# Twelve heads projected among the last attention units, and feed-forward turns in the gate banks

### What does this kernel compute?

```python
# N = 256 latents of width 512 attend to 4096 context rows, 16 heads of 32
q, k, v = fq_sym(q), fq_sym(k), fq_sym(v)          # 8-bit rounding; v has one scale per channel
attn = fq_unsigned(softmax(q @ k.T))
x = x + (attn @ v) @ Wp + bp                       # the output projection
x = x + mla(layernorm(x)) @ W_O                    # 16 heads of 128, with rope
h = act_quant(layernorm(x))
t = silu(h @ ternary(w_gate).T) * (h @ ternary(w_up).T)     # 256 x 2048
x = x + act_quant(fwht(t)) @ ternary(w_down).T     # ternary: round(w / mean|w|), clipped to -1..1
```

### What was edited?

The products of the first three groups of four heads (twelve of sixteen) with Wp, and the turns and stores ahead of them, move into steps 27 to 32 of the loop, one group's product at a place; VectorE adds their sum to the residual in steps 31 and 33. After the loop one group is left. GpSimd scales Wp and adds the bias to the residual, in VectorE's place, and x, Wp and the bias are loaded two heads earlier. In the feed-forward the turns use banks 0 and 1 and the Hadamard products 2 and 3, where the gates were, and wait for the silu of those banks and no longer for the multiplied gates; the store of the turned blocks has a buffer of its own. The down products move to banks 4 and 5. ScalarE scales two pieces of the down weights ahead of the silu table load and the others later, and VectorE clips and rounds two of the four pieces, which GpSimd did.

```diff
@@ -211,9 +211,11 @@
         xr = at(o_vb, [QT, D])
-        bp_sb = at(o_ctx + 79872, [D])
+        bp_sb = at(o_qt + 4 * (G - 1) * N, [D])
         assert off <= o_ctx + 79872 and o_ctx + 81920 == o_skb
-        oTx = at(o_skb + 14336, [G, N])
+        oTx = at(o_skb + 14336, [N])
+
+        oTx_first = at(o_qt, [G - 1, N])
         xn2 = at(o_skb + 18432, [QT, D])
@@ -233,7 +235,7 @@
         junk = at(rest + 15872, [WCH])
-        uT = at(rest + 19968, [2, 4, P])
+        uT = at(o_tail + 32768, [2, 4, P])
         tiT = at(rest, [IB, N], BF16)
@@ -338,6 +341,7 @@
         SLOT_END = UNITS + 3
+        FIRST_OUT = UNITS - 5
 
@@ -449,11 +453,9 @@
                     sp.dma_start(skb[:, n % RING], src.partition_broadcast(P)).then_inc(ld_skb[n % RING], 16)
-                if h == H - 2:
+                if h == H - 4:
 
                     sp.wait_ge(vproj, STEPS * G)
-                    sp.wait_ge(vtr, NCH * G)
-                    sp.wait_ge(vint, NCH * G)
                     sp.dma_start(xr, x.rearrange("(t p) d -> p t d", p=P)).then_inc(ld_xr, 16)
@@ -665,6 +667,25 @@
 
+            def turn_first(t):
+                free(7)
+                pe.wait_ge(pvu, QT * (H - HG))
+                for g in range(G - 1):
+                    last = pe.transpose(ps[:, 7, g * P:(g + 1) * P], o_all[:, t, g * P:(g + 1) * P], id32[:, :])
+                last.then_inc(oxt, 1)
+                read[7] = (oxe, t + 1)
+
+            def project_first(t, groups):
+                for g in groups:
+                    pe.wait_ge(wpp, g + 1)
+                    if g == 0:
+                        free(7)
+                    last = pe.matmul(ps[:, 7, :], oTx_first[:, g, t * P:(t + 1) * P], wp_sb[:, g, :],
+                                     start=(g == 0), stop=(g == G - 2))
+                if g == G - 2:
+                    last.then_inc(oxp, 1)
+                    read[7] = (xpart, t + 1)
+
             for s in range(UNITS + 2):
@@ -689,6 +710,10 @@
                     scores(s, 2)
+                if s == FIRST_OUT + 2:
+                    project_first(0, [0])
+                elif s in (FIRST_OUT + 3, FIRST_OUT + 5):
+                    project_first((s - FIRST_OUT - 3) // 2, [2])
                 for g, j, bank in steps[1:2] if s == 0 else []:
@@ -699,6 +724,10 @@
                     scores(s, 3)
+                if s in (FIRST_OUT, FIRST_OUT + 1):
+                    turn_first(s - FIRST_OUT)
+                elif s in (FIRST_OUT + 2, FIRST_OUT + 4):
+                    project_first((s - FIRST_OUT) // 2 - 1, [1] if s == FIRST_OUT + 2 else [0])
                 for g, j, bank in steps[2:] if s == 0 else []:
@@ -719,19 +748,16 @@
                     turn_values(group, 1)
-
-            for t in range(QT):
-                pe.wait_ge(pvu, UNITS)
-                for g in range(G):
-                    last = pe.transpose(ps[:, t, g * P:(g + 1) * P], o_all[:, t, g * P:(g + 1) * P], id32[:, :])
-                last.then_inc(oxt, 1)
-            pe.wait_ge(wpp, G)
-            for t in range(QT):
-                pe.wait_ge(oxe, t + 1)
-                for g in range(G):
-                    last = pe.matmul(ps[:, 2 + t, :], oTx[:, g, t * P:(t + 1) * P], wp_sb[:, g, :],
-                                     start=(g == 0), stop=(g == G - 1))
-                last.then_inc(oxp, 1)
+                if s == FIRST_OUT + 4:
+                    project_first(1, [1])
+
+            for t in range(QT):
+                pe.wait_ge(pvu, UNITS - QT + t + 1)
+                pe.transpose(ps[:, t, 0:P], o_all[:, t, D - P:D], id32[:, :]).then_inc(oxt, 1)
+            for t in range(QT):
+                pe.wait_ge(oxe, QT + t + 1)
+                pe.matmul(ps[:, 2 + t, :], oTx[:, t * P:(t + 1) * P], wp_sb[:, G - 1, :],
+                          start=True, stop=True).then_inc(oxp, 1)
             for t in range(QT):
@@ -861,20 +887,21 @@
                 else:
-                    pe.wait_ge(gd, 7 + n)
+                    pe.wait_ge(ga, 7 + n)
                 for b in range(4):
 
-                    last = pe.matmul(ps[:, 6 + n % 2, b // 2 * N:(b // 2 + 1) * N], uT[:, n % 2, b, :],
+                    last = pe.matmul(ps[:, 2 + n % 2, b // 2 * N:(b // 2 + 1) * N], uT[:, n % 2, b, :],
                                      had_sb[:, b % 2 * P:(b % 2 + 2) * P], start=(b % 2 == 0), stop=(b % 2 == 1))
                 last.then_inc(hp, 1)
 
             def down(t):
                 if t == 0:
-                    pe.wait_ge(wdr, 4)
+                    pe.wait_ge(wdv, 2)
+                    pe.wait_ge(wdr, 2)
                 for b in range(IB):
                     if b % 8 == 0:
                         pe.wait_ge(*((tid, 1) if t and b else (tie, 2 * t + b // 8 + 1)))
-                    last = pe.matmul(ps[:, 2 + t, :], tiT[:, b, t * P:(t + 1) * P],
+                    last = pe.matmul(ps[:, 4 + t, :], tiT[:, b, t * P:(t + 1) * P],
                                      wdb[b // 4][:, (b % 4) * D:(b % 4 + 1) * D], start=(b == 0), stop=(b == IB - 1))
@@ -895,10 +922,10 @@
                     else:
-                        pe.wait_ge(gd, 5 + n)
+                        pe.wait_ge(ga, 5 + n)
                     for b in range(4):
                         a = ((n % 4) * 4 + b) * P
-                        last = pe.transpose(ps[:, 4 + n % 2, b * P:(b + 1) * P], tt[1][:, t, a:a + P], id32[:, :])
+                        last = pe.transpose(ps[:, n % 2, b * P:(b + 1) * P], tt[1][:, t, a:a + P], id32[:, :])
                     last.then_inc(ut, 1)
@@ -1116,14 +1143,10 @@
 
-            def prepare_output():
-
-                dve.wait_ge(ld_wp, 32)
-                dve.wait_ge(ld_xr, 16)
-                for g in range(G):
-                    dve.tensor_scalar(wp_sb[:, g, :], wp_sb[:, g, :], sv[:, g:g + 1], None, ALU.mult).then_inc(wpp, 1)
-                for t in range(QT):
-                    dve.tensor_tensor(xr[:, t, :], xr[:, t, :], bp_sb, ALU.add).then_inc(xrb, 1)
+            def add_first(t):
+                dve.wait_ge(oxp, t + 1)
+                dve.wait_ge(xrb, t + 1)
+                dve.tensor_tensor(xr[:, t, :], xr[:, t, :], ps[:, 7, :], ALU.add).then_inc(xpart, 1)
 
@@ -1140,6 +1163,8 @@
                     scale_values(group)
+                if s == FIRST_OUT + 4:
+                    add_first(0)
                 if now:
@@ -1167,15 +1192,15 @@
                     out_scale((s - 2) // 2)
-                if s == UNITS + 1:
-                    prepare_output()
+                if s == FIRST_OUT + 6:
+                    add_first(1)
             dve.wait_ge(tp, NCH * UNITS)
             dve.memset(ones, 1.0).then_inc(ones_s, 1)
             dve.memset(magic[:, :], MAGIC).then_inc(ones_s, 1)
 
             def residual(t):
-                dve.wait_ge(oxp, t + 1)
-                dve.wait_ge(xrb, QT)
+                dve.wait_ge(oxp, QT + t + 1)
+                dve.wait_ge(xpart, QT)
                 return dve.tensor_tensor(x1[:, t, :], ps[:, 2 + t, :], xr[:, t, :], ALU.add)
@@ -1295,6 +1320,14 @@
 
+            for k in range(2):
+                dve.wait_ge(wdch, k + 1)
+                dve.tensor_scalar(wd32[k], wd32[k], MAGIC + 1.0, MAGIC - 1.0, ALU.min, ALU.max).then_inc(wdclip, 1)
+            for k in range(2):
+                dve.wait_ge(wdclip, k + 1)
+                dve.wait_ge(tern, 24)
+                dve.tensor_scalar(wdb[k], wd32[k], -MAGIC, None, ALU.add).then_inc(wdv, 1)
+
             def gated(n):
@@ -1353,14 +1386,20 @@
 
-
-            pool.wait_ge(wum, 1)
-            for k in range(4):
+            pool.wait_ge(ld_wp, 32)
+            pool.wait_ge(ld_xr, 16)
+            for g in range(G):
+                pool.tensor_scalar(wp_sb[:, g, :], wp_sb[:, g, :], sv[:, g:g + 1], 0.0, ALU.mult, ALU.add).then_inc(wpp, 1)
+            for t in range(QT):
+                pool.tensor_tensor(xr[:, t, :], xr[:, t, :], bp_sb, ALU.add).then_inc(xrb, 1)
+
+
+            pool.wait_ge(wdv, 2)
+            for k in (2, 3):
                 pool.wait_ge(wdch, k + 1)
                 pool.tensor_scalar(wd32[k], wd32[k], MAGIC + 1.0, MAGIC - 1.0, ALU.min, ALU.max).then_inc(wdclip, 1)
-            for k in range(4):
                 pool.wait_ge(wdclip, k + 1)
-                pool.wait_ge(tern, 3 * (KC + (3 if k < 2 else 4)))
+                pool.wait_ge(tern, 24)
                 pool.tensor_scalar(wdb[k], wd32[k], 1.0, -MAGIC, ALU.mult, ALU.add).then_inc(wdr, 1)
@@ -1475,6 +1514,11 @@
                     store_keys(STEPS - 1)
+            def store_first(t):
+                act.wait_ge(oxt, t + 1)
+                act.activation(oTx_first[:, :, t * P:(t + 1) * P],
+                               ps[:, 7, 0:(G - 1) * P].rearrange("p (k a) -> p k a", k=G - 1), ACT.Copy).then_inc(oxe, 1)
+
             for s in range(UNITS + 2):
@@ -1502,11 +1546,12 @@
                     store_values(group, 1)
-
-            for t in range(QT):
-                act.wait_ge(oxt, t + 1)
```

(24 more changed lines are left out.)

### Where does the old version spend its time?

The page is one execution under the profiler, slowest core; times in us unless marked ns, Lnnn a source line. Parts: engine busy times, 40 slices in busy tenths (PEclk is TensorE's granted clock), DMA queues, the critical chain, the costliest instruction groups (busy, mean ns, idle before and its releaser), DMA issues. The chain is left out here.

```text
span 608.8 us, 10686 instructions
## 1 busy us (share of the span) xinstructions
PE 544.0 (89%) x4318; PEld 345.0 (57%) x4318; DVE 450.4 (74%) x846; ACT 364.3 (60%) x426; POOL 38.2 (6%) x30
## 2 busy tenths in 40 slices
PE   2999999998999899989987868799997999966696
PEld 1444555544566566656655555688883566532383
DVE  2599999956899999989997963112663885973974
ACT  4625566446899889989987982102126374737343
POOL 0300000002000200020020000000000000007200
PEclk9999999999999999999987988799999999996999
DMA  9623200052354344435552896000606605100000
GB/s 323 235 71 112 95 1 1 0 191 103 105 205 145 140 139 140 161 118 168 176 174 94 295 426 269 1 0 1 276 1 273 291 2 208 57 12 1 1 1 35
DMA packets 18897, 76.81 MB, mean 126 GB/s; under 512 B 1952, under 2 KB 3104, under 8 KB 16800
## 3 DMA queue, kind: packets, MB, share of 16 engines
q1 hardware_dynamic: 18848, 76.13, 34.8%
HBM read 75.34 MB, written 0.79 MB: 125 GB/s over the span
## 5 line engine op out<-in xcount | busy, mean ns | idle before, releaser
L1063 DVE CUSTOM_DVE_ANT_0 arena<-ps,arena 128x1024 f32<-128x1024 f32 x128 | 152.3, 1220 | 15.9 <-issue 9.1
L1436 ACT ACTIVATE arena<-arena,small 128x4096 int16<-128x4096 f32 x32 | 121.5, 3798 | 2.9 <-DVE small L1076 2.8
L576 PE MATMUL ps<-arena 128*128 128x512 f16 x384 | 100.1, 380 | 0.0
L617 PE MATMUL ps<-small,arena 128*128 128x128 bf16 x1024 | 83.6, 229 | 9.9 <-DVE arena L1083 4.8
L542 PE MATMUL ps<-arena 128*128 128x512 f16 x384 | 85.2, 379 | 1.2 <-DVE arena L994 1.2
L617 PEld LDWEIGHTS ps<-small,arena 128*128 128x128 bf16 x1024 | 62.9, 102 | 19.0 <-issue 6.5
L754 PE MATMUL ps<-arena 128*128 128x256 f32 (+1 forms) x288 | 70.0, 403 | 0.7 <-ACT arena L1513 0.7
L1443 ACT ACTIVATE arena<-ps 128x512 int32<-128x512 int32 x96 | 56.9, 592 | 20.8 <-PE ps L617 20.5
L754 PEld LDWEIGHTS ps<-arena 128*128 128x128 f32 x288 | 56.7, 197 | 12.2 <-issue 3.3
L542 PEld LDWEIGHTS ps<-arena 128*128 128x128 f16 x384 | 37.2, 98 | 43.6 <-issue 1.5
L633 PEld LDWEIGHTS ps<-arena 128*128 128x128 f16 x1024 | 42.8, 97 | 29.2 <-issue 4.5
(11 more groups left out here) (156 smaller groups left out, 745.6 us busy)
## 6 DMA issues: line engine op xcount, KB each, us to landing
arena<-key_scales SPq DMA_DIRECT2D x64, 512.0 KB, 4.8
arena<-in_ctxT SPq DMA_DIRECT2D x8, 1024.0 KB, 5.5
arena<-in_wg SPq DMA_DIRECT2D x1, 4096.0 KB, 12.0
arena<-in_wo SPq DMA_DIRECT2D x1, 4096.0 KB, 12.0
arena<-in_wu SPq DMA_DIRECT2D x1, 4096.0 KB, 22.0
arena<-in_wd SPq DMA_DIRECT2D x4, 1024.0 KB, 5.9
arena<-in_wuq SPq DMA_DIRECT2D x1, 3072.0 KB, 25.0
arena<-in_wkr SPq DMA_DIRECT2D x1, 2048.0 KB, 13.8
```

Source lines behind the costliest of these rows:

```text
L576: last = pe.matmul(ps[:, bank, :], wv16[wpart][:, k, g * P:(g + 1) * P], ctx16[cpart][:, k, tok], start=(k == 0 and i == 0), stop=(k == KC ...
L617: last = pe.transpose(ps[:, bank, :].bitcast(BF16)[:, b * P:(b + 1) * P], p16[u % 2][:, (8 * q + b) * P:(8 * q + b + 1) * P].bitcast(BF16) ...
L1063: dve.tensor_tensor_reduce(sc[:, u % 2, i * SCW:(i + 1) * SCW], ps[:, 2 * (n % 2):2 * (n % 2) + 2, :].rearrange("p a b -> p (a b)"), skb[: ...
L1436: act.activation(p16[u % 2], sc[:, u % 2, :], ACT.Exp, bias=ebias[:, u % 2:u % 2 + 1], scale=sq[:, i:i + 1], accum_out=rsum[:, u:u + 1]).t ...
```

### How fast was the old version?

| what | value |
|---|---|
| median of 3 runs | 611.61 us |
| the profiled execution | 610.64 us, span 608.8 us |
| TensorE busy | 544.0 us (89%) |
| VectorE busy | 450.4 us (74%) |
| ScalarE busy | 364.3 us (60%) |
| GpSimd busy | 38.2 us (6%) |
| last attention unit to first projection of the second attention | 371.2 to 385.7 us |
| gate and up products | 554.6 to 570.7 us |
| turns and Hadamard products | 574.6 to 595.1 us |

### Faster or slower?

Run time went down by 2.5%.

The changed kernel takes 596.72 us in the median of five runs (594.12 to 597.28), against 611.5 us (609.02 to 614.25). The ratio is 0.9753, 95% interval 0.9722 to 0.9784, so 2.2 to 2.8% faster. The profiled execution took 594.12 us, the fastest of its five, with a span of 592.3 us.

What follows compares the result with a forecast made beforehand. It took waits that end last as the bound: a chain alone after the last unit, then the feed-forward, where VectorE would set the pace. 611.6 - 7 (projection) - 5.5 (feed-forward) = 599 us, range 595 to 604.5.

Steps and rivals of the forecast that it cites:

- Seven us from the projection: End of first attention: second residual add at about 374 us instead of 380.95, 7 us less, added unit work already counted.
- the end itself: Output projection after the last unit: only two turns, one 128-wide store and two products stay there.
- A charge of 1.5 us for the added work in the last units: Last units: six products of about 0.97 us, six turns, two stores and two VectorE adds cost about 1.5 us more.
- 5.5 us from the feed-forward: Feed-forward: 2 us, about 2 us of turn and store, some 1.7 us of slow first product; about 5.5 us gained.
- Earlier gates, 2 us: Feed-forward: ScalarE scales two weight pieces instead of three before the table load, so gates start about 2 us earlier.
- Turn, store and slow first products, 3.7 us: Feed-forward: first-half products end before VectorE's second-half butterflies; about 2 us of turn and store, some 1.7 us of product gained.
- VectorE's four added passes: Feed-forward: VectorE's four added passes fit where it waits for the first gate.
- The way to a slower kernel: Products and adds delay VectorE's chain 3 us in each of five units, weight loads crowd scale rows: 616 us; slower 0.03.

### Why was the prediction right, and which of its terms were off?

**Main cause.** Two chains lost work that nothing useful ran beside. At the end of the first attention, turns and products took 10.05 us from VectorE's last store of outputs to the second residual add; with twelve of sixteen heads done before, 3.14 us. In the feed-forward, 53.7 us became 47.7: the first half's turns and Hadamard products now run beside VectorE's butterflies of the second half (3.2 us), the gates start earlier, and the first butterfly is shorter. Each half was run by itself: with the projection part alone the kernel took 603.7 us, with the feed-forward part alone 604.6, against 610.4. Predicted were 599 us (595 to 604.5), measured 596.7.

**Seven us from the projection: right in kind, two terms mis-sized.** The second residual add was put at 374 us and came at 370.29; 1.6 us of that arose ahead of unit 27 and is not counted as an effect of the change. From unit 27 on it came 9.1 us earlier. What was said of the end itself fits (about 3 us from the last store to that add; 3.14 measured). Two terms ahead of it were mis-sized:

- *A charge of 1.5 us for the added work in the last units.* It was too high. Steps 27 to 31 took 25.15 us with all the added work and 24.73 before, 0.4 us more; against the kernel with only the preparation moved to GpSimd (24.13 us, at a clock of 0.92 against 0.93) it is 1.0 us. Six extra products that nobody reads, put at the same places in that kernel, gave 24.59 us. VectorE's share in these steps (23.3 of 24.7 us before) was the reason for the charge; but TensorE had 5.1 us to spare there, and took most of the products in it.
- *The clock was left out.* After the last exponentials TensorE has little to do but the last turns and small products, and there the four kernels without early products (the one before and three with other parts of the change) were granted a mean clock of 0.50 to 0.87. The changed kernel, the projection part alone and the unread products had 1.00 each, that is 2.4 GHz throughout. That stretch took 10.32 us before and 7.72 after; moving the preparation off VectorE alone gave 9.17, at a clock of 0.50, and the unread products on top 7.73. The Trainium skill's page "TensorE: Matmul & The Clock Gate" (What's actually happening) states that the throttled clock is the default and that activity releases it. By that rule the early products help the work behind them, and the trace agrees: 9.17 us at 0.50, 7.73 us at 1.00, though with more products to do.

**Not foreseen: something is given back.** From the second residual add to the first projection of the second attention it took 6.29 us instead of 4.78. TensorE stood for 4.5 us ahead of the eight turns there (2.9 us before), and they ran at a granted clock of 0.50, that is 1.2 GHz (1.98 us on the chain). Then 0.79 us passed behind the last store. TensorE's program waits there for the rotary tables; the last of these loads was issued at 366.92 us and landed 9.6 us later, at 376.5, and the first projection started at 376.58. With the projection part alone it landed at 377.4 us and the first projection started at 377.52. Before, it was there at about 378 us for a start at 385.73. That this load is the new wait is read from these times; no run took it away.

So the closeness of the 7 us is in part luck. Up to the first projection of the second attention the gain is 7.6 us: a cost charged too high and a clock left out on one side, what was given back on the other.

**5.5 us from the feed-forward: 6.0 measured, but made up otherwise.** The terms of the prediction, 2, about 2 and some 1.7 us, add up to 5.7, not 5.5.

- *Earlier gates, 2 us.* From the first residual add to the first gate's weight load it took 11.16 us instead of 13.13; of these 2 us, 1.7 were left at the start of the first butterfly.
- *Turn, store and slow first products, 3.7 us.* This was 3.2: from the end of the first butterfly to the last Hadamard product it took 24.1 us instead of 27.3. With the banks and waits changed alone it is 24.1 as well, the whole stretch 50.5 instead of 53.7 us, and the kernel 607.2 us. The first half's products are off the chain, and VectorE sets the pace, as predicted. (They ran faster too, 1.99 us for the first eight passes instead of 3.39, but beside VectorE that gains nothing.)
- *The first butterfly, left out.* It took 2.57 us before and 1.46 after, since GpSimd had nearly finished by then. These 1.1 us make up for what the other two terms lacked, and that is luck.

VectorE's four added passes fit: they ended by 545.5 us, and VectorE still stood 0.93 us before its first multiplication of gates.

**The way to a slower kernel** (units set back by 3 us each, crowded scale rows) did not come about: steps 27 to 31 took 25.15 us against 24.73. Its 616 us do not follow from its terms either: five times 3 us on top of 599 give 614, and on top of 611.6, with the gains gone, 626.6.

A shorter second attention (154.31 us instead of 155.66) is in the trace as well; the kernel with only the gate banks changed had 154.47 there, so it is not counted as an effect of the change.

### What carries over to other kernels?

Work at the end of a loop that waits for only a part of the loop's results can go into the last steps, where the engine has gaps, even if its neighbour is nearly full: here all of it cost 0.4 to 1.0 us in 25. Look for the gaps of the engine that takes the work, not only for those of the one that sets the step. Before pricing such a move, read the granted clock behind it too, for filler ahead of a thin stretch can speed that stretch up. And when a chain gets shorter, look at the loads that its end waits for, and at what is still coming in when they are issued; they are the next thing to be late.

### What did the runs show of the hardware?

- **GpSimd and VectorE stop each other.** The first butterfly is an add of two float32 tiles in SBUF and takes 1.22 us alone. GpSimd's rounding still ran for 1.49 us of it before, 0.38 after, 0.88 with the feed-forward part alone and 1.84 with the gate banks alone (end of GpSimd's last pass less start of the butterfly). The butterfly took 2.57, 1.46, 1.95 and 2.91 us, that is 1.35, 0.24, 0.73 and 1.69 us too long: each time the whole overlap but 0.14 to 0.15 us. With the projection part alone it went the other way first: a pass of GpSimd that came up while the first butterfly ran took 2.87 us instead of 1.90, and the second butterfly, begun beside that pass, took 2.91 us. The Trainium skill's page "SBUF — State Buffer" (Summary: rules for kernel authors) says that a VectorE operation with two SBUF inputs and a GpSimd operation that reads SBUF block each other, the second until the first has finished. These five kernels agree with it.
- **Filler products keep up the clock of the work behind them.** Six products that change nothing raised the mean granted clock from 0.50 to 1.00 in the 8 to 9 us after the last exponentials, one execution each; the products that followed gained 1.3 us more. In the seven traces the three kernels with early products, useful or not, have 1.00 there and the four without 0.50 to 0.87. The total of the one execution with the unread products did not move (609.8 us against 609.6); at a lower clock its Hadamard products lost 1.6 us.
- **A small load lands behind the large ones ahead of it.** The 64 KB rotation matrix took 8.1 us to land before and 9.6 us after, where it is issued 3 us earlier. In all seven traces it landed 0.8 to 0.9 us after the last 1 MB weight load of the second attention, which was issued 16 to 20 us ahead of it: at 378.0 and 377.1 us before, at 376.5 and 375.7 us after. So an earlier issue brought little here; that the weights hold it up is read from these times, and no run took them away.
